# The first layer's query bias moved from TensorE to VectorE, and the adapter's first product split over the two column halves of the array

## The chip, the cores and the metric

One core of one Trainium2 chip runs the whole program. The metric is the device time of one execution in microseconds, the median over several runs. Before the change it is 1704.53 us (3 runs, 1703.83 to 1711.43).

## What is computed

x is 64 sequences of 128 tokens by 256 features; ctx has the same shape. Two layers follow each other, each a cross attention and a feed-forward part, all with a residual:

```
x = x + attention0(layernorm(x), ctx)     # 16 heads of 16, biases b_q, b_k, b_v, b_o, a mask
x = x + relu(layernorm(x) @ Wq1.T + b1) @ Wq2 + b2      # ternary weights, 1024 hidden
x = x + attention1(layernorm(x), ctx)     # no biases, keys masked by a length
x = x + base(layernorm(x)) + adapter(layernorm(x))
```

The two lines that the change touches are

```
query = q @ w_q + b_q                                    # attention0
a = relu(x @ Wa_down[idx] + ba_down[idx])                # adapter: 256 -> 64, idx chosen for each sequence
```

idx is one of 8 experts, the one whose autoencoder rebuilds the sequence with the smallest loss. Wa_down[idx] is 256 by 64, and a second product takes a (64 wide) back to 256.

## The kernel before

The 64 sequences are taken in 32 pairs. A pair is 256 tokens (T). The work on one pair is cut into several dozen steps, and `at(t, o)` says that a step with offset o is done for pair p at slot t = 16p + o. The order is written out by hand, once for each engine, as the body of a loop over t: in the steady state each engine runs, in 16 slots, pieces of five or six different pairs. Every engine works its own list strictly in order, and semaphores (the class `Signal`) hold an instruction until another engine has done its part. So a wait in the middle of a list holds everything behind it.

The parts that matter here:

- `queries(0, p)` (TensorE, offset -5) computes the transposed queries of the first layer into bank "q0" of psD: for each half m of the 256 features two float32 matmuls (k = 0, 1) of 128x128 by 256 tokens, and then one bf16 matmul that adds the bias: `bqr` holds b_q as three bf16 parts (high, middle, low) in rows 0, 32 and 64, zeros elsewhere, and the moving operand `anyb` is 1 for a token that has any allowed key and 0 for the others. A float32 matmul is two records in the trace.
- `high(0, 0, p)` (ScalarE, offset -6, line 620) copies the 512 columns of q0 to float16. `low(0, 0, p)` (VectorE, line 832) writes the rest, q0 minus that copy, as a second float16 tile. `spill` and `stack` (SyncE's queue) send both to DRAM and back as the stacked operand `qs` of the score products.
- The score products use two banks. `scores` (line 1165) writes psS, and VectorE's `maximum` takes the row maxima (line 850 or 858) before the next one may write. `scores_t` (line 1177) writes psX, and ScalarE's `exps` (line 629) must have read it before the next `scores_t`. Both are done eight times for each pair and layer.
- `down(p)` (TensorE, offset 76, line 1259) is the adapter's first product: for each of the two sequences b two float32 matmuls (k = 0, 1) of 128x128 by 128 tokens. The stationary operand is `adapter[:, b, k*R:k*R+128]`, so only the first 64 of its 128 columns are the weights wanted; the lower 64 partitions of the result are not used. `a_relus` (ScalarE, line 680) adds the bias, applies relu and writes `aT`; `up(p)` multiplies on.
- At the start VectorE splits b_q into its three parts in a chain of small instructions (lines 958 to 965). TensorE waits for the last of them before its first product, and VectorE does them ahead of its first statistics.

The orders around the change, in one round of 16 slots: TensorE does scores_t(0, ., 4), scores(1, ., 2), queries(0), scores_t(0, ., 5), scores(1, ., 3), down, scores_t(0, ., 6), scores(1, ., 4), mix(0, ., 0), up. ScalarE does exps(0, ., 4), high(0, 0), exps(0, ., 5), a_relus, h_highs, exps(0, ., 6). VectorE does maximum(1, ., 2), statistics(3), maximum(1, ., 3), low(0, 0), split_max, maximum(1, ., 4). The down beside queries(0, p) belongs to pair p - 5.

Of the kernel before, what the change touches and what calls it, by code (L numbers as in the profile page):

```python
# [8 lines left out]
F32 = mybir.dt.float32  # L9
F16 = mybir.dt.float16  # L10
BF16 = mybir.dt.bfloat16
# [16 lines left out]
R = 64  # L28
# [68 lines left out]
def build(nc, x, lens, mask, mask_t, wq0, bq0, wk0, bk0, wv0, bv0, wo0, bo0, w1t, b1, w2t, b2,  # L97
          wq1, wk1, wv1, wo1, w_base, wd1, bd1, wd2, bd2, adapters, ctx_in, out):
    with ExitStack() as ctx:
        def sb(name, shape, dt):  # L100
            return ctx.enter_context(nc.sbuf_tensor(name, shape, dt))
# [4 lines left out]
        def sem(name):  # L106
            return ctx.enter_context(nc.semaphore(name))

        def signal(name, per=1):
            return Signal(sem(name), per)  # L110
# [11 lines left out]
        wd1s = sb("wd1s", [P, KD, E, R], F32)  # L122
        wd2s = sb("wd2s", [P, E // 2, D], F32)
        bks = sb("bks", [P, KD], F32)
        bqr = sb("bqr", [65, D], BF16)
        bvb = sb("bvb", [P, D], F32)
        bob = sb("bob", [P, D], F32)
        b2b = sb("b2b", [P, D], F32)
# [62 lines left out]

        w1_ld = dif[:].rearrange("p e k t -> p (e k t)")
        w2_ld = hhl[:].rearrange("p a k t -> p (a k t)").bitcast(F32)
        bq_ld = work[0:65, 0, 0]
        bq_rest = work[0:65, 0, 1]
        bq_part = xs16[0:65, 0, 0].bitcast(BF16)

        S = pb("psS")
        X = pb("psX")
# [58 lines left out]
        best_loss = signal("best_loss", PB)  # L258
        expert_found = signal("expert_found", PB)
        any_row = signal("any_row")  # L260
        keep_ready = signal("keep_ready")
        all_col = signal("all_col")

# [19 lines left out]
        w_early, w_late, ffn_w_loaded = sem("w_early"), sem("w_late"), sem("ffn_w_loaded")  # L283
        len_loaded, len_stored = sem("len_loaded"), sem("len_stored")
        consts_set, consts_ready = sem("consts_set"), sem("consts_ready")
        bq_zero, bq_steps = sem("bq_zero"), sem("bq_steps")
        len_steps, rows_set, dve_set = sem("len_steps"), sem("rows_set"), sem("dve_set")
        q_rows_set = sem("q_rows_set")
        gamma_part, gamma_sum, quant = sem("gamma_part"), sem("gamma_sum"), sem("quant")
# [7 lines left out]
        def rows(w):  # L297
            return w.rearrange("(k p) n -> p k n", p=P)

        def col(b):  # L300
            return b.rearrange("(k p) -> p k", p=P)

        def everywhere(b):
            return b.rearrange("(a n) -> a n", a=1).to_broadcast([P, D])

        EARLY = [(wk[0][:], rows(wk0)), (bks[:], col(bk0)), (wq[0][:], rows(wq0)), (bob[:], everywhere(bo0)),
                 (wv[0][:], rows(wv0)), (bvb[:], everywhere(bv0))]
        EARLY += [(bq_ld[32 * k:32 * k + 1], bq0.rearrange("(a n) -> a n", a=1)) for k in range(3)]
        LATE = [(wo[0][:], rows(wo0)), (b2b[:], everywhere(b2)), (b1s[:], col(b1)), (wk[1][:], rows(wk1)),
                (wq[1][:], rows(wq1)), (wv[1][:], rows(wv1)), (wo[1][:], rows(wo1)), (wb[:], rows(w_base)),  # L310
                (bd1s[:], bd1.rearrange("(m e) r -> (e r) m", e=2))]
# [7 lines left out]
        def _(sp):  # L319
# [71 lines left out]

            load(0, True)
            with nc.allow_non_contiguous_dma(reason="biases, one or a few for each partition, once"):
                sp.wait_ge(bq_zero, 1)
                for dst, src in EARLY:
                    sp.dma_start(dst, src).then_inc(w_early, 16)
                sp.wait_ge(rows_set, 1)
                sp.dma_start(const_dram, const_rows[:]).then_inc(len_stored, 16)
                sp.dma_start(w1_ld.rearrange("p (k f) -> p k f", k=KD), rows(w1t)).then_inc(ffn_w_loaded, 16)
                sp.dma_start(w2_ld.rearrange("p (k d) -> p k d", k=KF), rows(w2t)).then_inc(ffn_w_loaded, 16)  # L400
                sp.dma_start(lens_c[:], lens.rearrange("(n a) -> n a", a=1)).then_inc(len_loaded, 16)
                sp.dma_start(lens_r[:], lens.rearrange("(a n) -> a n", a=1).to_broadcast([P, B])).then_inc(len_loaded, 16)
# [39 lines left out]

        @block.gpsimd
        def _(pool):
            nc.gpsimd.memset(work[0:65, 0, 0], 0.0).then_inc(bq_zero, 1)
            nc.gpsimd.memset(ident[:], 0.0).then_inc(consts_set, 1)
            nc.gpsimd.memset(ones[:], 1.0).then_inc(consts_ready, 1)
            nc.gpsimd.memset(onesb[:], 1.0).then_inc(consts_ready, 1)
# [141 lines left out]
        def _(act):  # L590
# [15 lines left out]
                nc.scalar.activation(dst, src, ACT.Copy).then_inc(xT_copied[s].sem, 1)  # L606

            def high(l, j, p):
                (k_ready if j else q_ready)[l].done(act, p)
                if p:  # L610
                    act.wait_ge(scr_written[l][j], 16 * p)
                src = bank[f"{'qk'[j]}{l}"]
                sig = (k_high if j else q_high)[l]
                if l == 0 and j:
                    for m in range(KD):
                        ins = nc.scalar.activation(packed[l][j][:, 0, m], src[:, m * T:m * T + T], ACT.Identity,
                                                   bias=bks[:, m:m + 1])
                    ins.then_inc(sig.sem, 1)
                else:
                    nc.scalar.activation(packed[l][j][:, 0].rearrange("p m t -> p (m t)"), src[:], ACT.Copy)\  # L620
                        .then_inc(sig.sem, 1)
# [53 lines left out]
            def a_relus(p):  # L675
                down_ready.done(act, p)
                up_ready.done(act, p - 1)
                act.wait_ge(gathered, 16 * PB * (p + 1))
                for b in range(PB):
                    nc.scalar.activation(aT[0:R, b * P:b * P + P], bank["down"][0:R, b * P:b * P + P], ACT.Relu,  # L680
                                         bias=adapter[0:R, b, AW - 1:AW]).then_inc(a_relu.sem, 1)

            act.wait_ge(w_early, 16 * len(EARLY))
            for t in range(FIRST, END):
# [85 lines left out]
        def _(dve):  # L770
# [39 lines left out]

            def any_rows(p):
                cnt_ready.done(dve, p)
                q_ready[0].done(dve, p - 1)
                src = bank["cnt"][:, 0:T]
                nc.vector.tensor_scalar(anyb[:], src, P - 0.5, None, ALU.is_lt).then_inc(any_row.sem, 1)
                masked.done(dve, p - 2)
                nc.vector.scalar_tensor_tensor(out=keep[:, p % 2].rearrange("p b t -> p (b t)"), in0=src, scalar=P - 0.5,
                                               in1=mtb[:].rearrange("p b t -> p (b t)"), op0=ALU.is_gt,
                                               op1=ALU.is_ge).then_inc(keep_ready.sem, 1)

            def low(l, j, p):
                (k_high if j else q_high)[l].done(dve, p)
# [124 lines left out]
                nc.vector.tensor_tensor(blk, bank["up"][:], blk, ALU.add).then_inc(y_ready.sem, 1)  # L947

            nc.vector.memset(const_rows[:], 0.0).then_inc(rows_set, 1)
            nc.vector.memset(bqr[:], 0.0).then_inc(bq_steps, 1)  # L950
            for l in range(2):
                nc.vector.memset(v2[l][:], 1.0).then_inc(dve_set, 1)
            nc.vector.memset(aT[R:R + 2, :], 1.0).then_inc(dve_set, 1)
# [1 line left out]
                .then_inc(rows_set, 1)  # L955
            dve.wait_ge(dve_set, 3)
            dve.wait_ge(w_early, 16 * len(EARLY))
            nc.vector.tensor_copy(bq_part, bq_ld).then_inc(bq_steps, 1)
            for n in range(3):
                dve.wait_ge(bq_steps, 3 * n + 2)  # L960
                nc.vector.tensor_copy(bqr[32 * n:32 * n + 1], bq_part[32 * n:32 * n + 1]).then_inc(bq_steps, 1)  # L961
                if n < 2:
                    nc.vector.tensor_tensor(bq_rest, bq_rest if n else bq_ld, bq_part, ALU.subtract).then_inc(bq_steps, 1)
                    dve.wait_ge(bq_steps, 3 * n + 4)
                    nc.vector.tensor_copy(bq_part, bq_rest).then_inc(bq_steps, 1)
            dve.wait_ge(consts_ready, 4)
            for t in range(FIRST, END):
                for p in at(t, 64):
# [74 lines left out]
                    maximum(1, p, 2)  # L1043
                for p in at(t, 58):
                    statistics(3, p)
                for p in at(t, 43):
                    maximum(1, p, 3)
                for p in at(t, -5):
# [42 lines left out]
        def _(pe):  # L1091
# [39 lines left out]
            def queries(l, p):  # L1131
                dst = dense(f"q{l}", q_low[l], p)
                xT_copied[2 * l].done(pe, p)
                src = (xT2 if l else xT0)
                if l == 0:
                    any_row.done(pe, p)
                for m in range(KD):
                    for k in range(KD):
                        ins = nc.tensor.matmul(dst[:, m * T:m * T + T], wq[l][:, k, m * P:m * P + P], src[:, k],  # L1139
                                               start=(k == 0), stop=(l == 1 and k == KD - 1))  # L1140
                    if l == 0:
                        ins = nc.tensor.matmul(dst[:, m * T:m * T + T], bqr[:, m * P:m * P + P], anyb[0:65],
                                               start=False, stop=True)
                ins.then_inc(q_ready[l].sem, 1)

            def values(l, p):
# [107 lines left out]
            def down(p):  # L1254
                dst = dense("down", a_relu, p)
                pe.wait_ge(gathered, 16 * PB * (p + 1))
                for b in range(PB):
                    for k in range(KD):
                        ins = nc.tensor.matmul(dst[:, b * P:b * P + P], adapter[:, b, k * R:k * R + P],
                                               xT3[:, p % 2, k, b * P:b * P + P], start=(k == 0), stop=(k == KD - 1))  # L1260
                ins.then_inc(down_ready.sem, 1)

# [10 lines left out]

            pe.wait_ge(w_early, 16 * len(EARLY))
            pe.wait_ge(consts_ready, 4)
            pe.wait_ge(bq_steps, 9)
            for t in range(FIRST, END):
                for p in at(t, 64):
                    reconstruct(p, 1)
# [140 lines left out]
def lay_out_adapters(wa_down, wa_up, ba_up, b_base, ba_down):  # L1420
    a = np.zeros((E, P, AW), np.float32)
    for k in range(KD):
        a[:, :, k * R:k * R + R] = wa_down[:, k * P:k * P + P, :]
    a[:, 0:R, KD * R:KD * R + D] = wa_up
    a[:, R, KD * R:KD * R + D] = ba_up
    a[:, R + 1, KD * R:KD * R + D] = b_base
    a[:, 0:R, AW - 1] = ba_down
    return a


# [25 lines left out]
```

## Time and profile before

| | before |
|---|---|
| median of 3 runs | 1704.53 us |
| the profiled execution | 1706.53 us |
| its span, first to last instruction | 1704.7 us |
| TensorE matmul busy | 1554.4 us (91%), 15136 records |
| VectorE busy | 1271.5 us (75%) |
| ScalarE busy | 912.5 us (54%) |
| GpSimd busy | 1098.4 us (64%) |
| bias matmuls, line 1142 | 17.9 us, 64 records |
| down, line 1259 | 37.3 us, 256 records |
| idle time of ScalarE before line 620, released by line 1142 | 49.7 us |

All times are of one execution under the profiler. Busy times of TensorE overlap a little: the end of a matmul is modelled, and the next one starts before it; the distance from one start to the next is the time that a piece really takes. In rows of the timeline the columns are start, duration (both us), engine, line, operation, what it writes and reads, and how many of its kind were merged into the row; in square brackets stands the idle time of the engine just before, and what ended it.

### The profile page before, as it was taken

Reading aid. Unit: us, or ns where it says so; the run is one execution under the profiler, and the core shown is the slowest. Engines: PE = TensorE matmul, PEld = TensorE weight load, DVE = VectorE, ACT = ScalarE, POOL = GpSimd, SP = SyncE. Lnnn points to the kernel's source line nnn. Section 1 sums busy time; section 2 is a strip of 40 time slices with the busy share of each in tenths; the row PEclk is TensorE's granted clock in tenths of the full one; section 3 lists DMA queues with packets and bytes.
Section 4 is the critical chain, followed back from the end, with each engine's and each line's share of the span. In section 5 each row is a group of like instructions: output and inputs, shape, how many; then the busy total and the mean of one; then the engine's idle time right before and its main releaser. Section 6 shows DMA issues by size and latency. Waiting matters only on the chain.

```text
span 1704.7 us, 43831 instructions
## 1 busy us (share of the span) xinstructions
PE 1554.4 (91%) x15136; PEld 1282.7 (75%) x15136; DVE 1271.5 (75%) x5086; ACT 912.5 (54%) x2465; POOL 1098.4 (64%) x1198
## 2 busy tenths in 40 slices
PE   2567999999999999999999999999999999999875
PEld 1356788888888887888888888888888888877654
DVE  6446778888777788887777888877777888876542
ACT  0133556655555566555555566555555665555532
POOL 4377777666667766667677766666677667666200
PEclk7689999999999999999999999999999999999977
DMA  8446565656566655565666555556656565643311
GB/s 194 77 74 90 83 101 98 96 95 95 96 105 96 107 94 96 94 91 95 104 104 99 95 96 99 92 94 102 106 92 103 95 96 96 94 77 55 54 29 31
DMA packets 286212, 157.23 MB, mean 92 GB/s; under 512 B 38820, under 2 KB 281640, under 8 KB 285992
## 3 DMA queue, kind: packets, MB, share of 16 engines
q1 hardware_dynamic: 285992, 154.44, 56.0%
q8 instruction: 121, 1.98, 0.6%
q14 instruction: 99, 0.81, 0.2%
HBM read 111.36 MB, written 41.96 MB: 90 GB/s over the span
## 4 chain that ended last, share of the span: by engine, by line
PE 45%; DVE 24%; DMA 12%; issue 9%; SPq 7%; POOL 2%; ACT 1%; POOLq 0%; DVEq 0%; ACTq 0%
DMA qs<-scr 10%; DVE dif L924 7%; DVE dump L858 7%; PE psD L1234 6%; PE psD L1223 6%; SPq L375 4%; PE psS L1165 4%; PE psD L1202 4%; PE psD L1139 4%; PE psD L1268 3%; PE psD L1215 3%; PE psX L1177 3%; PE psD L1244 3%; SPq L359 2%; PE psV L1190 2%
## 5 line engine op out<-in xcount | busy, mean ns | idle before, releaser
L629 ACT ACTIVATE pT<-psX 128x512 f32<-128x512 f32 x512 | 304.9, 595 | 289.4 <-PE psX L1177 289.2
L522 POOL TENSOR_TENSOR pT<-pT,keep 128x512 f32<-128x512 f32 x256 | 318.6, 1271 | 5.5 <-ACT pT L629 5.5
L507 POOL TENSOR_SCALAR xn<-xr,mv,rstd 128x256 f32<-128x256 f32 x256 | 311.4, 1224 | 10.1
L481 POOL TENSOR_SCALAR veps<-mv 128x2 f32<-128x2 f32 x128 | 29.2, 228 | 405.6 <-DVE mv L803 403.1
L1165 PE MATMUL psS<-ks,qs 65*128 65x128 f16 x2048 | 203.4, 222 | 68.4 <-DMA qs<-scr 50.4
L850 DVE TENSOR_REDUCE mx<-psS 128x4 f32<-128x512 f32 x256 | 173.9, 679 | 119.4 <-PE psS L1165 119.4
L858 DVE CUSTOM_DVE_ANT_0 dump<-psS,bias 128x128 bf16<-128x128 f32 x1024 | 234.1, 285 | 34.2 <-PE psS L1165 31.6
L673 ACT ACTIVATE dif<-dif 128x256 f32<-128x256 f32 x512 | 208.6, 411 | 49.8 <-DVE dif L924 47.9
L924 DVE SCALAR_TENSOR_TENSOR dif<-psD,bd2s,xT 128x256 f32<-128x256 f32 x512 | 213.7, 471 | 21.1 <-PE psD L1244 21.1
L1177 PE MATMUL psX<-qs,ks 67*128 67x128 f16 x2048 | 199.7, 219 | 28.8 <-DMA qs<-mrows 18.5
L1165 PEld LDWEIGHTS psS<-ks,qs 65*128 65x128 f16 x2048 | 136.8, 98 | 114.9 <-issue 70.6
L527 POOL TENSOR_TENSOR hhl<-work,hhl 128x512 f16<-128x512 f32 x128 | 148.1, 1158 | 108.4 <-ACT hhl L659 108.1
L1177 PEld LDWEIGHTS psX<-qs,ks 67*128 67x128 f16 x2048 | 141.4, 97 | 92.2 <-issue 40.0
L1244 PE MATMUL psD<-hd,wd2s 64*128 64x256 f32 x1024 | 145.7, 404 | 2.3 <-DVE dif L924 2.3
L653 ACT ACTIVATE work<-psD,b1s 128x256 f32<-128x256 f32 x256 | 107.8, 475 | 71.2 <-PE psD L1215 60.1
L1190 PE MATMUL psV<-pT,v 128*32 128x128 f32 x4096 | 140.1, 278 | 5.2 <-POOL pT L522 3.4
L1127 PE MATMUL psD<-ctxT,wk 128*128 128x256 f32 x512 | 124.6, 387 | 13.3 <-DVE bqr L961 13.3
L1202 PE MATMUL psD<-wo,attT 128*128 128x256 f32 x512 | 130.8, 401 | 3.7 <-DVE attT L893 3.7
L1215 PE MATMUL psD<-xs,w1q 128*128 128x256 f16 x1024 | 132.9, 272 | 1.3 <-DVE xs L906 1.3
L1139 PE MATMUL psD<-xT,wq 128*128 128x256 f32 x512 | 131.2, 392 | 0.7 <-issue 0.7
L1150 PE MATMUL psD<-wv,ctxT 128*128 128x256 f32 x512 | 130.4, 400 | 0.0
L1223 PE MATMUL psD<-w2q,hhl 128*128 128x256 f16 x1024 | 122.0, 273 | 0.5 <-POOL hhl L527 0.5
(103 smaller groups left out, 3006.7 us busy)
## 6 DMA issues: line engine op xcount, KB each, us to landing
scr<-packed SPq DMA_DIRECT2D x128, 256.0 KB, 2.4
ks<-scr SPq DMA_DIRECT2D x256, 128.0 KB, 5.3
qs<-scr SPq DMA_DIRECT2D x256, 128.0 KB, 4.4
adapter<-in_adapters SPq DMA_DIRECT2D x64, 192.5 KB, 3.7
xr<-in_x SPq DMA_DIRECT2D x32, 256.0 KB, 2.8
ctxT<-in_ctx SPq DMA_DIRECT2D x32, 256.0 KB, 3.0
qs<-mrows SPq DMA_DIRECT2D x512, 2.0 KB
out_y<-xr SPq DMA_DIRECT2D x32, 256.0 KB, 7.2
```

Of the source, the lines that this page charges most:

```text
L507: nc.gpsimd.tensor_scalar(xn[:, XN[s], b], xr[:, p % NX, b], mv[:, s, b, 0:1], rstd[:, s, b:b + 1], ALU.subtract, ALU.mult).then_inc(norme ...
L522: nc.gpsimd.tensor_tensor(blk, blk, keep[:, p % 2, j // 4].unsqueeze(1).to_broadcast([P, 4, P]), ALU.mult).then_inc(masked.sem, 1)
L629: nc.scalar.activation(pT[:, j], X[:], ACT.Exp, scale=SCALE).then_inc(exp_done[l].sem, 1)
L673: nc.scalar.activation(blk, blk, ACT.Square, accum_out=acc[:, e, b:b + 1]).then_inc(squared.sem, 1)
L858: ins = nc.vector.tensor_tensor_reduce(out=dump[:, a], in0=S[:, a * P:a * P + P], in1=bias0[:, p % 2, b], scale=1.0, scalar=-3e38, op0=ALU ...
L924: nc.vector.scalar_tensor_tensor(out=dif[:, e % 4, k], in0=bank[f"rec{e}"][:, k * T:k * T + T], scalar=bd2s[:, e, k:k + 1], in1=xT3[:, p % ...
L1139: ins = nc.tensor.matmul(dst[:, m * T:m * T + T], wq[l][:, k, m * P:m * P + P], src[:, k], start=(k == 0), stop=(l == 1 and k == KD - 1))
L1165: ins = nc.tensor.matmul(S[:, a * P:a * P + P], qs[0:MASK_ROW + 1, r, h, t0:t0 + P], ks[0:MASK_ROW + 1, r, h, t0:t0 + P], start=True, stop ...
L1177: ins = nc.tensor.matmul(X[:, a * P:a * P + P], ks[0:ROWS, r, h, t0:t0 + P], qs[0:ROWS, r, h, t0:t0 + P], start=True, stop=True)
L1202: ins = nc.tensor.matmul(dst[:, b * D:b * D + D], attT[:, l, b, k], wo[l][:, k], start=(k == 0), stop=(k == KD - 1))
L1223: ins = nc.tensor.matmul(dst[:, b * D:b * D + D], hhl[:, n % 2, n // 2, b * P:b * P + P], w2q[:, n // 2], start=(n == 0), stop=(n == 2 * K ...
L1244: ins = nc.tensor.matmul(dst[s][:, k * T:k * T + T], wd2s[half, m, k * P:k * P + P], hd[half, m], start=True, stop=True)
```

## The change

`queries(0, p)` has only its eight float32 records; the two bias matmuls are gone, and so are `bqr`, its start-up chain, and the wait of TensorE for `any_row`. A new step of VectorE, `bias_q(p)` at offset -5 between statistics(3) and maximum(1, ., 3), waits for the queries and adds b_q times `anyb` to q0 in place, in PSUM, in two instructions of 128x256. `high(0, 0, p)` waits for this step instead of for the queries. `down` takes 64 columns for each sequence, writes sequence 0 to partitions 0 to 63 and sequence 1 to partitions 64 to 127, and does both sequences for k = 0 and then both for k = 1.

```
-        bqr = sb("bqr", [65, D], BF16)
+        bqs = sb("bqs", [P, KD], F32)
...
-        EARLY = [(wk[0][:], rows(wk0)), (bks[:], col(bk0)), (wq[0][:], rows(wq0)), (bob[:], everywhere(bo0)),
-                 (wv[0][:], rows(wv0)), (bvb[:], everywhere(bv0))]
-        EARLY += [(bq_ld[32 * k:32 * k + 1], bq0.rearrange("(a n) -> a n", a=1)) for k in range(3)]
+        EARLY = [(wk[0][:], rows(wk0)), (bks[:], col(bk0)), (wq[0][:], rows(wq0)), (bqs[:], col(bq0)),
+                 (bob[:], everywhere(bo0)), (wv[0][:], rows(wv0)), (bvb[:], everywhere(bv0))]
...
             def high(l, j, p):
-                (k_ready if j else q_ready)[l].done(act, p)
+                (k_ready[l] if j else q_ready[1] if l else q_biased).done(act, p)
...
-                    nc.scalar.activation(aT[0:R, b * P:b * P + P], bank["down"][0:R, b * P:b * P + P], ACT.Relu,
-                                         bias=adapter[0:R, b, AW - 1:AW]).then_inc(a_relu.sem, 1)
+                    nc.scalar.activation(aT[0:R, b * P:b * P + P], bank["down"][R * b:R * b + R, b * P:b * P + P],
+                                         ACT.Relu, bias=adapter[R * b:R * b + R, b, AW - 1:AW]).then_inc(a_relu.sem, 1)
...
+            def bias_q(p):
+                q_ready[0].done(dve, p)
+                any_row.done(dve, p)
+                for m in range(KD):
+                    part = bank["q0"][:, m * T:m * T + T]
+                    ins = nc.vector.scalar_tensor_tensor(out=part, in0=anyb[:], scalar=bqs[:, m:m + 1], in1=part,
+                                                         op0=ALU.mult, op1=ALU.add)
+                ins.then_inc(q_biased.sem, 1)
...
                 for p in at(t, 58):
                     statistics(3, p)
+                for p in at(t, -5):
+                    bias_q(p)
                 for p in at(t, 43):
                     maximum(1, p, 3)
...
-                if l == 0:
-                    any_row.done(pe, p)
...
-                                               start=(k == 0), stop=(l == 1 and k == KD - 1))
-                    if l == 0:
-                        ins = nc.tensor.matmul(dst[:, m * T:m * T + T], bqr[:, m * P:m * P + P], anyb[0:65],
-                                               start=False, stop=True)
+                                               start=(k == 0), stop=(k == KD - 1))
...
-                for b in range(PB):
-                    for k in range(KD):
-                        ins = nc.tensor.matmul(dst[:, b * P:b * P + P], adapter[:, b, k * R:k * R + P],
+                for k in range(KD):
+                    for b in range(PB):
+                        ins = nc.tensor.matmul(dst[R * b:R * b + R, b * P:b * P + P], adapter[:, b, k * R:k * R + R],
                                                xT3[:, p % 2, k, b * P:b * P + P], start=(k == 0), stop=(k == KD - 1))
...
-            pe.wait_ge(bq_steps, 9)
```

The adapters' table in DRAM gets a second copy of its bias column, in rows 64 to 127.

## Rows read from the trace of the kernel before

**Rows 1.** Busy time by stretch: us, each engine's busy time (count), clock, DMA share, GB/s

```profile
750.00:850.00 100.00, 97.83 (x979) 81.16 (x972) 81.06 (x328) 59.26 (x160) 69.84 (x77) 1.00 0.60 96
```

**Rows 2.** Waits of TensorE from 250 to 1500 us: total us, times, longest

```profile
PE psS L1165 <- DMA qs<-scr: 15.6, 25, 1.1
PE psX L1177 <- DMA qs<-mrows: 12.6, 26, 0.6
```

**Rows 3.** Chain of waits from 850 to 900 us: start, us, what

```profile
854.80 0.22 DVE mrows L872
...
859.10 5.65 DMA qs<-scr
...
864.88 0.38 PE psS L1165 x4
...
887.01 1.66 DVE dif L924 x4
```

**Rows 4.** Timeline of TensorE around queries(0) and down, in the steady state

```profile
821.93 0.28 PE L1142 MATMUL psD<-anyb,bqr 65*128 65x256 bf16 x1
822.05 1.03 PE L1139 MATMUL psD<-xT,wq 128*128 128x256 f32 x4
822.91 0.27 PE L1142 MATMUL psD<-anyb,bqr 65*128 65x256 bf16 x1
823.03 0.39 PE L1177 MATMUL psX<-qs,ks 67*128 67x128 f16 x4
...
823.47 1.11 PE L1259 MATMUL psD<-xT,adapter 128*128 128x128 f32 x8
824.42 0.39 PE L1177 MATMUL psX<-qs,ks 67*128 67x128 f16 x4
824.65 0.39 PE L1165 MATMUL psS<-ks,qs 65*128 65x128 f16 x4
824.96 1.08 PE L1190 MATMUL psV<-pT,v 128*32 128x128 f32 x32
825.98 1.13 PE L1268 MATMUL psD<-wb,xT 128*128 128x256 f32 x4
```

**Rows 5.** Timeline of ScalarE in the same stretch

```profile
823.22 0.60 ACT L620 ACTIVATE packed<-psD 128x512 f16<-128x512 f32 x1 [1.63 <-PE psD L1142]
...
823.72 0.59 ACT L629 ACTIVATE pT<-psX 128x512 f32<-128x512 f32 x1
```

**Rows 6.** Timeline of VectorE in the same stretch

```profile
822.63 0.30 DVE L803 BATCH_NORM_AGGREGATE mv<-stats 128x2 f32<-128x6 f32 x2
...
823.68 0.69 DVE L850 TENSOR_REDUCE mx<-psS 128x4 f32<-128x512 f32 x1 [0.74 <-PE psS L1165]
```

**Rows 7.** Timeline of VectorE, pairs of two-tensor instructions of 128x256 from PSUM

```profile
860.01 0.72 DVE L840 TENSOR_TENSOR v<-psD,bvb 128x256 f32<-128x256 f32 x2
...
862.79 0.87 DVE L827 SCALAR_TENSOR_TENSOR packed<-psD,bks,packed 128x256 f16<-128x256 f32 x2
```

**Rows 8.** Timeline of the fourth pair's queries, before the first down

```profile
151.20 0.60 ACT L620 ACTIVATE packed<-psD 128x512 f16<-128x512 f32 x1 [0.43 <-PE psD L1142]
...
152.34 0.40 PE L1177 MATMUL psX<-qs,ks 67*128 67x128 f16 x4 [0.73 <-ACT pT L629]
```

**Rows 9.** Chain of waits at the third pair

```profile
108.68 4.91 DMA scr<-packed
```

**Rows 10.** Timeline of the first 30 us: VectorE, TensorE, ScalarE

```profile
10.58 0.29 DVE L958 CAST xs<-work 65x256 bf16<-65x256 f32 x1 [0.53 <-DMA work<-in_bq]
...
13.09 0.75 DVE L799 BATCH_NORM_STATS2 stats<-xr 128x6 f32<-128x256 f32 x2
...
22.30 2.28 DVE L1075 TENSOR_REDUCE gam<-hhl 128x1 f32<-128x2048 f32 x1
...
25.20 0.60 ACT L620 ACTIVATE packed<-psD 128x512 f16<-128x512 f32 x1 [3.94 <-PE psD L1142]
```

**Rows 11.** Timeline of TensorE near the end, the last pair's down

```profile
1693.51 2.08 PE L1259 MATMUL psD<-xT,adapter 128*128 128x128 f32 x8 [5.00 <-DMA adapter<-in_adapters]
```

More of the change, by code:

```diff
@@ L193, in build @@
         w2_ld = hhl[:].rearrange("p a k t -> p (a k t)").bitcast(F32)
-        bq_ld = work[0:65, 0, 0]
-        bq_rest = work[0:65, 0, 1]
-        bq_part = xs16[0:65, 0, 0].bitcast(BF16)
         S = pb("psS")
@@ L260, in build @@
         any_row = signal("any_row")
+        q_biased = signal("q_biased")
         keep_ready = signal("keep_ready")
@@ L285, in build @@
         consts_set, consts_ready = sem("consts_set"), sem("consts_ready")
-        bq_zero, bq_steps = sem("bq_zero"), sem("bq_steps")
         len_steps, rows_set, dve_set = sem("len_steps"), sem("rows_set"), sem("dve_set")
@@ L393, in _ @@
             with nc.allow_non_contiguous_dma(reason="biases, one or a few for each partition, once"):
-                sp.wait_ge(bq_zero, 1)
                 for dst, src in EARLY:
@@ L444, in _ @@
         def _(pool):
-            nc.gpsimd.memset(work[0:65, 0, 0], 0.0).then_inc(bq_zero, 1)
             nc.gpsimd.memset(ident[:], 0.0).then_inc(consts_set, 1)
@@ L812, in any_rows @@
                 cnt_ready.done(dve, p)
-                q_ready[0].done(dve, p - 1)
+                q_biased.done(dve, p - 1)
                 src = bank["cnt"][:, 0:T]
@@ L949, in _ @@
             nc.vector.memset(const_rows[:], 0.0).then_inc(rows_set, 1)
-            nc.vector.memset(bqr[:], 0.0).then_inc(bq_steps, 1)
             for l in range(2):
@@ L957, in _ @@
             dve.wait_ge(w_early, 16 * len(EARLY))
[L958 to L965, printed above, removed]
             dve.wait_ge(consts_ready, 4)
@@ L1427, in lay_out_adapters @@
     a[:, 0:R, AW - 1] = ba_down
+    a[:, R:2 * R, AW - 1] = ba_down
     return a
```

## The prediction, made before the changed kernel was run

> **What bounds the kernel now.** I read busy time by stretch first, then TensorE's waits in the steady state, then the chain of waits, and then the timeline around the change. In a stretch of 100 us TensorE is busy for 97.8, VectorE for 81, ScalarE for 59, at the full granted clock [rows 1]. From 250 to 1500 us TensorE waits for two things in each round of 16 slots, both DMAs: 15.6 us in 25 waits and 12.6 us in 26 [rows 2]. That is 26 rounds of about 48 us with 1.1 us of waiting in each, and no wait for ScalarE. The chain shows where these waits come from: VectorE's maxima end at 855.0, SyncE issues, a DMA of 5.65 us lands, TensorE starts at 864.9 and runs without a gap until 887.0, where VectorE, which had been waiting, takes over [rows 3]. VectorE then works through a full list until the next round's maxima. So the round is a loop: about 22 us of TensorE, then VectorE, SyncE, a DMA. The queries and down lie in TensorE's part (821.0 to 824.4 in the round before [rows 4]). A delay or a gain there moves VectorE's part, the DMA and the next round.
>
> **The bias matmuls.** Each costs the distance to the next start: 821.93 to 822.05 and 822.91 to 823.03, so 0.12 us each and 0.24 us a round off TensorE [rows 4].
>
> **The step on VectorE.** Two scalar_tensor_tensor of 128x256, one operand in PSUM. The same instruction in this shape, with its result in SBUF, takes 0.87 us for a pair; the simpler two-operand form takes 0.72 [rows 7]. A result in PSUM is shown nowhere in this size. I take 0.87, as that is the same operation; the bounds are 0.72 and 1.1, the latter for two that don't overlap at all with some room for the write. VectorE itself can afford it: its statistics end at 822.93, and it then stood idle for 0.74 us before the next maximum at 823.68 [rows 6]. The step fits there but for 0.13 us. It is no load on VectorE that I fear, but the place of the step in ScalarE's path.
>
> The Trainium skill ("VectorE: DVE Perf Modes", "The TRN2 errata") puts an operation from PSUM at 120 + 256 cycles of 0.96 GHz, 0.39 us. By that figure the pair would be 0.78 us, between my two rows; the sum would come out 2 us lower, and the row of the same operation decides.
>
> **The wait that this adds.** ScalarE works strictly in order: high(0, 0), exps(0, ., 5), a_relus, h_highs. High used to start 0.04 us after the modelled end of the queries (822.91 + 0.27 = 823.18, start 823.22), the next exps 0.50 later at 823.72, ending at 824.31 [rows 4, 5]. TensorE, after scores_t, scores and down, came to scores_t(0, ., 6) at 824.42 right behind down: it needs the bank that exps reads. It arrived 0.11 us after exps had ended, so there is nearly no slack here. Now follow the change, in the same round:
> - queries end at 823.18 - 0.24 = 822.94;
> - VectorE has just finished its statistics and starts 0.04 later, 822.98; the pair ends at 823.85;
> - high starts at 823.89, exps at 824.39, exps ends at 824.98;
> - TensorE starts scores_t(0, ., 6) 0.06 later, the distance seen where it does wait for exps (151.20 + 0.49 + 0.59 = 152.28 against 152.34 [rows 8]): 825.04.
>
> Against 824.42 that is 0.62 us later in each round. In place of two matmuls TensorE gets a wait of over one microsecond. That such a wait stands on TensorE's path and isn't hidden is seen in an early pair: where down doesn't yet lie between, TensorE waits 0.73 us at the same place for the same exps behind the same high [rows 8]. Behind TensorE's wait stand scores(1, ., 4), mix, up and everything down to 887.0, and VectorE waits for them. low(0, 0) and its spill come some 0.3 us later; they are needed only in the following round's first scores and have many microseconds.
>
> With the pair at 0.72 the delay is 0.47, with 1.1 it is 0.85. To break even the pair would have to take 0.25 us, less than one instruction.
>
> **Down.** It takes 0.95 us now (823.47 to 824.42). Mix, with four columns of tiles side by side, issues 32 pieces of the same 128 columns of moving data in 1.02 us (824.96 to 825.98), a quarter of the time a full piece needs [rows 4]; so two side by side should give about 0.5 us for down, and 0.4 to 0.45 saved. Were halves not to run side by side, nothing is saved. But down is finished, either way, before TensorE comes to the wait for exps: at 824.2 or at 823.75, with the wait ending at 825.04. In 27 rounds the saving goes wholly into that wait and is worth nothing. It counts only where there are no queries(0) any more, in the last five pairs: 1.0 us in the last one, which runs at the half clock (2.08 us for eight pieces) on the path to the end [rows 11], and about 0.7 in all for the others. Total -1.7 us, between 0 and -3.
>
> The Trainium skill ("TensorEngine Tiling (Array Packing)", "Key Properties") says that a change of the tiling mode drains the array, and down now has one that its neighbours lack. The trace agrees for mix: 0.31 us from the start of the scores ahead of it to its own start, where 0.23 is the usual step (824.42 to 824.65) [rows 4]. Drained twice, down would save 0.1 to 0.2 us less; in the 27 rounds this, too, would vanish in the wait.
>
> **Start.** The split of b_q goes: VectorE's first statistics move from 13.09 to about 10.6 us, and with them all that leads to the first queries. But the first high now waits for VectorE, whose big reductions for the ternary weights end at 24.6 and can move up only as their load allows; high was at 25.2 [rows 10]. I take half of the gain, -1.2 us (bounds 0 and -2.5). The next pair is limited by SyncE; pairs 2 to 4 have the queries' spill on the chain directly (108.68 [rows 9]), 0.6 us each, +1.8 (bounds 0 and 3).
>
> **Sum.** 27 rounds (pairs 5 to 31, those whose queries lie beside a down) x 0.62 = 16.7; + 1.8 - 1.2 - 1.7 = +15.6 us. On the profiled execution, 1706.5 us, that is 1722.1. This execution is 2.0 us above the median of the runs, 1704.5, so the median should be **1720.1 us**, 0.9% slower. With the bounds of the pair alone the 27 rounds give 12.7 or 23.0, so 1716 to 1726; with the other bounds 1713 to 1730.
>
> **Rivals.**
> - *The delay is made good by the DMA waits (faster).* TensorE has 1.1 us of waiting later in each round. If VectorE's and SyncE's part does not really hang on this stretch of TensorE, the DMAs land when they do now and TensorE runs into them with less waiting: per round -0.24 - 0.45 of work, + 1.3 of new wait (823.75 to 825.04), - 1.1 of old waits = -0.5 us; times 27 -13.5, with the edges -14.6: 1690 us. It decides if VectorE's part starts at the same distance from the DMA as now. For it: those waits exist, in every round. Against: the chain has VectorE waiting for TensorE at 887.0. 14%.
> - *Half of it is made good (no change).* Only the wait for mrows (12.6 us in all) is absorbed, or the hand-overs are shorter than I take: +0.1 to 0.3 a round, 1707 us with the edges. For it: the two waits have different sources. 17%.
> - *The step is slower than I take (slower still).* PSUM written and read in one bank, or the step late because the statistics are late: the pair at 1.1 or a start 0.25 late, 0.87 a round, 1727 us. For it: no row has a PSUM result of this size. 12%.
> - *The halves don't run side by side.* No effect in the rounds; the time rises by 1.7 to 1722. It goes with any of the above and shows in down's own row.
>
> **Chances and range.** The forecast has 57%. 0.5% (8.5 us) is what a measurement can tell from no change. The slower cases are the forecast and the third rival, 69%, less the forecast's low tail; the faster ones are the first rival and a little of the second: 15%; within 0.5%: 18%; slower: 67%. The range 1700 to 1730 leaves out the first rival and little else.
>
> **What would show it.** In the changed profile: TensorE has a wait at line 1177 for ScalarE's exps of about 1.2 us in each round, and its matmul busy time is down by some 17 us for the bias and 14 or so for down. ScalarE's idle time before the high copy is released by VectorE's new line, about 0.7 us longer each. The new line has 64 instructions of 0.45 to 0.5 us. The DMA waits stay near 1.1 us a round. Down's eight records span 0.5 to 0.6 us. I am wrong if TensorE has no wait at line 1177 after down, if the DMA waits shrink by as much as the new one grows, or if the round is not about 0.6 us longer.

## The result: 0.8% slower, as forecast, by one wait of TensorE

| | before | changed |
|---|---|---|
| median, us (7 runs each) | 1708.97 | 1722.35 |
| ratio, 95% interval | | 1.0083, 1.0066 to 1.0099 |
| span of the profiled execution, us | 1704.7 | 1718.6 |
| once more, beside other runs of before | 1706.22 | 1719.15, ratio 1.0071 (1.0052 to 1.0090) |

The forecast was a ratio of 1.0092 and 1720.1 us, 15.6 us more than before. Measured are 13.4 us more between the medians and 13.9 between the spans; the 1720.1 was counted from a median of 1704.53 us over three runs, which over seven is 1708.97, so the differences are what compares. The line of busy times from the changed kernel's page:

```profile
PE 1543.5 (90%) x15072; PEld 1264.3 (74%) x15072; DVE 1295.8 (75%) x5141; ACT 918.6 (53%) x2465; POOL 1097.9 (64%) x1197
```

TensorE has 11 us less to do and VectorE 24 us more, and the kernel is 14 us longer. TensorE's waits from 250 to 1500 us in the changed kernel, to be set against [rows 2] (total us, times, longest):

```profile
PE psX L1168 <- ACT pT L623: 26.5, 25, 1.3
PE psS L1156 <- DMA qs<-scr: 14.8, 25, 1.3
PE psX L1168 <- DMA qs<-mrows: 12.1, 25, 0.7
```

The two DMA waits are what they were (26.9 us in 25 rounds, 1.08 each; before 28.2 in 26, 1.08 each). The first row is new: 1.06 us in every round, for ScalarE's exps. The timeline of the changed kernel around it, TensorE first, answers to [rows 4]:

```profile
825.71 1.95 PE L1133 MATMUL psD<-xT,wq 128*128 128x256 f32 x8
827.49 0.39 PE L1168 MATMUL psX<-qs,ks 67*128 67x128 f16 x4
827.72 0.39 PE L1156 MATMUL psS<-ks,qs 65*128 65x128 f16 x4
828.04 0.66 PE L1250 MATMUL psD<-xT,adapter 128*64 128x128 f32 x8
829.75 0.40 PE L1168 MATMUL psX<-qs,ks 67*128 67x128 f16 x4 [1.05 <-ACT pT L623]
```

then VectorE and ScalarE in the same stretch, to be set against [rows 5, 6]:

```profile
827.33 0.30 DVE L797 BATCH_NORM_AGGREGATE mv<-stats 128x2 f32<-128x6 f32 x2
827.70 0.88 DVE L820 SCALAR_TENSOR_TENSOR psD<-anyb,bqs,psD 128x256 f32<-128x256 bf16 x2
828.48 0.68 DVE L853 TENSOR_REDUCE mx<-psS 128x4 f32<-128x512 f32 x1
...
828.61 0.60 ACT L614 ACTIVATE packed<-psD 128x512 f16<-128x512 f32 x1 [2.21 <-DVE psD L820]
829.10 0.59 ACT L623 ACTIVATE pT<-psX 128x512 f32<-128x512 f32 x1
```

Read it from the top: the queries end (modelled) at 827.66, the step runs 827.70 to 828.58, high starts at 828.61, exps at 829.10, ends at 829.69, and TensorE goes on at 829.75. From the first query matmul to this scores_t it is 4.04 us; before it was 3.40 (821.02, a row earlier than those shown, to 824.42). That is 0.64 us, where 0.62 had been worked out. The chain of waits of the changed kernel now leaves TensorE at this place and comes back:

```profile
825.87 1.80 PE psD L1133 x8
827.67 0.03 issue
827.70 0.89 DVE psD L820 x2
...
829.10 0.60 ACT pT L623
829.70 0.04 issue
829.75 0.40 PE psX L1168 x4
...
843.86 1.66 DVE dif L927 x4
```

The last row is VectorE's part of the loop, which still begins where TensorE ends its own [rows 3].

**Where the 13.9 us between the two spans lie.** I take the start of each pair's down as the mark of a round. From the program's start to the first down: 242.08 us before, 241.62 changed, -0.5. The next 26 rounds: 1257.66 and 1273.16 us, +15.5, that is 48.37 against 48.97 us a round. The rest: 204.96 and 203.82 us (spans less the last mark), -1.1; this stretch holds one more of the waits, so without it it is 1.7 shorter. The last down's eight pieces take 1.12 us by their records, where [rows 11] has 2.08:

```profile
1707.77 1.12 PE L1250 MATMUL psD<-xT,adapter 128*64 128x128 f32 x8 [5.17 <-DMA adapter<-in_adapters]
```

That is not 1.0 us of the whole, though. From the start of this down the program runs for another 10.80 us, and 11.15 before: behind it the granted clock came back to full at 1700.6 us in the trace of before, and in the changed kernel's it stayed at half to the end. So 0.35 us lie here. Where the rest of the 1.7 comes from is not shown, and it is no more than profiles of one kernel differ by: the stretch behind the 27th mark is 205.7 us in one profile of the bias-only kernel (see the experiments) and 203.3 in the other.

### The profile page after: what moved, and what is told of

Its sections match the earlier page's. It is cut to its first block, busy times and chain, and to the rows that moved or that the text cites. A ratio compares the mean times of both kernels' runs of the same rounds, so it can differ in the third digit from the quotient of the medians.

```text
span 1718.6 us, 43787 instructions
## 1 busy us (share of the span) xinstructions
PE 1543.5 (90%) x15072; PEld 1264.3 (74%) x15072; DVE 1295.8 (75%) x5141; ACT 918.6 (53%) x2465; POOL 1097.9 (64%) x1197
## 4 chain that ended last, share of the span: by engine, by line
PE 41%; DVE 26%; DMA 12%; issue 10%; SPq 7%; ACT 2%; POOL 1%; POOLq 0%; DVEq 0%; ACTq 0%
DMA qs<-scr 11%; DVE dif L927 8%; DVE dump L861 7%; PE psD L1225 6%; PE psD L1214 6%; SPq L371 4%; PE psD L1133 4%; PE psD L1193 4%; PE psS L1156 4%; PE psD L1259 3%; PE psD L1206 3%; SPq L355 3%; PE psX L1168 3%; PE psD L1235 2%; DVE otok L884 2%
```

## Experiments

The ratios are to runs of the kernel before on the same chip, with their 95% intervals. The round is from the profile: the start of the first down to that of the 27th, over 26. How far ratios taken on different chips may be compared is said with the bias-only kernel below.

| kernel | ratio | round, us |
|---|---|---|
| before | 1 | 48.37 |
| changed | 1.0083 (1.0066 to 1.0099) | 48.97 |
| changed, once more | 1.0071 (1.0052 to 1.0090) | 48.94 |
| bias on VectorE only | 1.0055 (1.0040 to 1.0070) | 49.01 |
| bias on VectorE only, once more | 1.0090 (1.0068 to 1.0111) | 48.95 |
| halves of down only | 0.9993 (0.9981 to 1.0005) | 48.33 |
| changed, high moved | 0.9960 (0.9942 to 0.9978) | 48.25 |
| changed, step doubled | 1.0458 (1.0438 to 1.0478) | 51.26 |
| changed, high and step moved | 0.9911 (0.9896 to 0.9927) | 47.81 |
| changed, no bias | 0.9930 (0.9915 to 0.9945) | 48.09 |
| changed, one instruction more | 1.0251 (1.0236 to 1.0267) | 49.82 |
| both moved, down as before | 0.9964 (0.9950 to 0.9978) | 48.04 |
| both moved, no bias | 0.9901 (0.9885 to 0.9917) | 47.87 |
| before, high moved | 1.0004 (0.9992 to 1.0016) | 48.37 |

### Each half of the change alone

Bias only:

```
-                for k in range(KD):
-                    for b in range(PB):
-                        ins = nc.tensor.matmul(dst[R * b:R * b + R, b * P:b * P + P], adapter[:, b, k * R:k * R + R],
+                for b in range(PB):
+                    for k in range(KD):
+                        ins = nc.tensor.matmul(dst[:, b * P:b * P + P], adapter[:, b, k * R:k * R + P],
```

> The bias on VectorE, down as before. Theory A (the whole loss is one wait of TensorE: scores_t behind exps, behind high, behind the new step of VectorE; down's saving is swallowed by it): the rounds are as long as in the changed kernel, and only the last down is slower again, so +1 us on the changed kernel, ratio to before 1.009 (1.007 to 1.011); TensorE's wait for exps in each round shrinks from 1.05 to about 0.65 us. Theory B (part of the loss comes from down, from draining the array twice or from its rows on the upper partitions): clearly below the changed kernel, 1.004 or less.

```profile
829.73 1.11 PE L1250 MATMUL psD<-xT,adapter 128*128 128x128 f32 x8
831.54 0.40 PE L1168 MATMUL psX<-qs,ks 67*128 67x128 f16 x4 [0.70 <-ACT pT L623]
```

The round is as long as the changed kernel's; the wait is 0.70 instead of 1.05 us, as down fills the rest of it. All of the loss is the bias's. The timed ratio, 1.0055, was below theory A's range (1.007 to 1.011), though, and above theory B's (1.004 or less). Both kernels were therefore run once more, side by side on one chip:

> The changed kernel itself, on one chip and beside the same runs of the kernel before as the bias-only kernel, whose rounds were as long in the profile (49.01 against 48.97 us) but whose timed ratio came out at 1.0055 against 1.0083. Theory A: the two are equal within 0.1%, apart from 1 us at the end, and the difference was one of chips and runs: here 1.0055 to 1.0085 for both. Theory K (the changed kernel's longer wait, 1.05 us against 0.70, costs TensorE its clock in some rounds of some runs): 0.2% or more above the bias-only kernel, with a lower granted clock.

> The bias-only kernel once more, beside the changed kernel. Theory A: within 0.1% of it. Theory K: 0.2% or more below it, 1.0055.

The changed kernel came out at 1.0071 (1.0052 to 1.0090), the bias-only one at 1.0090 (1.0068 to 1.0111), 1.7 us above it, with rounds of 48.94 and 48.95 us. So the first difference was one between runs, and theory K falls. It also shows what a ratio is worth here: one kernel came out at 1.0055 on one chip and at 1.0090 on another, a distance that the intervals do not cover. Differences of 0.3% between ratios from different chips are therefore not read below; the rounds decide.

Halves only: the edit of down put into the kernel before, with the bias matmuls kept.

> The bias matmuls as before, down by halves. Theory A: TensorE reaches scores_t 0.4 us earlier, but exps, which ended 0.11 us before TensorE came, holds it; a round is 0.05 to 0.1 us shorter, 27 rounds -2 us, the end -1.3, ratio 0.998 (0.997 to 0.999), and the trace has a new wait for exps of about 0.3 us in each round. Theory C (down is on the path by its own length): -0.4 us a round, ratio 0.993. Theory B: above 1.

```profile
822.33 0.66 PE L1259 MATMUL psD<-xT,adapter 128*64 128x128 f32 x8
823.13 0.40 PE L1177 MATMUL psX<-qs,ks 67*128 67x128 f16 x4
```

No change that can be measured. The next scores_t starts 0.80 us after down; it was 0.95 before [rows 4], and where nothing holds it (next section) it is 0.59. The round is 0.04 us shorter. The wait shows not at the matmuls but at their weight loads, for which the waits from 250 to 1500 us list exps as releaser of 18.1 us in 51 waits, against 8.6 in 26 before (those stand at another place of the round): 25 new waits of 0.38 us, about theory A's 0.3.

### Out of ScalarE's way, then out of VectorE's

High behind exps(0, ., 5):

```
-                for p in at(t, -6):
-                    high(0, 0, p)
                 for p in at(t, 11):
                     exps(0, p, 5)
+                for p in at(t, -5):
+                    high(0, 0, p)
```

> The changed kernel with one step of ScalarE's list moved: high(0, 0) behind exps(0, ., 5) instead of ahead of it. Theory A: exps no longer waits for VectorE, TensorE finds the bank free right behind down, and both savings come through: 0.24 + about 0.35 us a round less than before, 27 rounds -16, edges -2: ratio 0.989 (0.987 to 0.992). Theory D (VectorE's 0.88 us more in each round is what costs, wherever ScalarE waits): stays within 0.3% of the changed kernel, 1.008.

```profile
822.08 0.66 PE L1250 MATMUL psD<-xT,adapter 128*64 128x128 f32 x8
822.67 0.40 PE L1168 MATMUL psX<-qs,ks 67*128 67x128 f16 x4
823.27 0.23 PEld L1156 LDWEIGHTS psS<-ks,qs 65*128 65x128 f16 x4 [0.37 <-DVE mx L853]
823.27 0.40 PE L1156 MATMUL psS<-ks,qs 65*128 65x128 f16 x4 [0.20 <-DVE mx L853]
```

```profile
821.74 0.88 DVE L820 SCALAR_TENSOR_TENSOR psD<-anyb,bqs,psD 128x256 f32<-128x256 bf16 x2
822.53 0.68 DVE L853 TENSOR_REDUCE mx<-psS 128x4 f32<-128x512 f32 x1
```

Neither theory's number came: 0.996. The wait for exps is gone, but only 0.12 us a round are gained. The rows of the two engines show why. The step also stands ahead of maximum(1, ., 3), so this ends at 823.21, and scores(1, ., 4) needs the bank that it reads. The wait in brackets, 0.20, counts from the modelled end of the matmuls ahead; the weight load (PEld) waits 0.37, and from scores_t to scores it is 0.60 us (822.67 to 823.27) where 0.23 is usual. So 0.37 us are lost here, as much as down had saved (0.95 to 0.59). The step had two things queued behind it, one on each engine; the larger had hidden the smaller. This was missing in my account.

Both moved: besides, high goes behind a_relus as well, and

```
-                for p in at(t, -5):
-                    bias_q(p)
                 for p in at(t, 43):
                     maximum(1, p, 3)
+                for p in at(t, -5):
+                    bias_q(p)
```

> The changed kernel with two steps moved: on VectorE the bias step behind maximum(1, ., 3) instead of ahead of it, on ScalarE high(0, 0) behind exps(0, ., 5) and a_relus. Moving high alone shortened the round by 0.12 us against before and left a new wait of 0.2 us for maximum(1, ., 3), which stands behind the bias step. Theory A2 (the step costs only through what is queued behind it, on both engines: exps on ScalarE, maximum on VectorE): now neither wait is left, 0.24 + 0.36 = 0.6 us a round off, 27 rounds -16, edges -2, ratio to before 0.989 (0.987 to 0.992). Theory D2 (0.88 us more work on VectorE in each round shows somewhere in its own part of the loop): 0.995 or above.

```profile
813.25 1.95 PE L1133 MATMUL psD<-xT,wq 128*128 128x256 f32 x8
...
815.58 0.66 PE L1250 MATMUL psD<-xT,adapter 128*64 128x128 f32 x8
816.17 0.40 PE L1168 MATMUL psX<-qs,ks 67*128 67x128 f16 x4
816.43 0.40 PE L1156 MATMUL psS<-ks,qs 65*128 65x128 f16 x4
```

From the queries to scores_t it is 2.92 us (3.40 before), and no wait stands behind it. The round is 0.56 us shorter than before the change, where 0.60 was expected. That this is so close is in part luck: 0.48 of it are on this path, and some 0.08 are DMA waits that came out shorter (26.2 us from 250 to 1500 us, 28.2 before), which I had not counted. The ratio, 0.9911, lies in theory A2's range, and the kernel is 0.9% faster than before and 1.7% faster than the changed one. Of all the kernels here that leave nothing out of the computation this is the fastest.

Three controls belong to it. First, the same without the bias step:

> The kernel with both steps moved, without the bias step; the first layer's query bias is left out of the computation. Theory A2 (with nothing waiting behind it the step costs nothing, VectorE having idle time there): same round as with the step, 47.8 us, ratio to before 0.990 to 0.992. Theory D2 (VectorE's load costs a part even so): 0.2 us a round or more below it, 0.987 or less.

0.9901 against 0.9911, rounds of 47.87 and 47.81 us. In this place 64 instructions, 31 us of VectorE's time (64 x 0.486), cost nothing that can be measured. Second, the order alone in the kernel before:

> The kernel before, with high(0, 0) behind exps(0, ., 5) and a_relus on ScalarE, nothing else changed. Theory A: exps had ended 0.11 us before TensorE came, so there was no wait to remove: no change, 0.999 to 1.001. If the order alone brings something, then part of what the kernel with both steps moved gains is not the change's: 0.998 or less.

1.0004. Third, both moved and down as before:

> As the kernel with both steps moved, but with down as before the change. With no wait for exps behind it, down counts by its length: 0.36 us a round more than with the halves, 27 rounds +10, the end +1.3, ratio to before 0.995 to 0.997, 0.6 to 0.7% above the kernel with both steps moved. If the halves bring nothing even without the wait, the two are the same.

0.9964, inside the range given. The halves are worth 0.23 us a round (48.04 - 47.81); I had 0.36. The rows say where the rest is: down takes 0.36 us less (0.59 to the next start, before 0.95), but it starts 0.32 us after the scores ahead of it instead of 0.22 (823.25 to 823.47), so 0.26 is left.

### The price of the step by its length

No bias at all, with ScalarE's and VectorE's order as in the changed kernel:

> The changed kernel without the bias step; the first layer's query bias is left out of the computation, high(0, 0) waits for the queries alone. Theory A: the queries end 0.24 us earlier, so exps ends 0.24 earlier and TensorE, which comes 0.6 earlier, still waits for it: the round is 0.3 us shorter than before, ratio 0.994 (0.992 to 0.996), and the trace keeps a wait for exps of some 0.3 us. Against the changed kernel 0.9 us a round less for a step of 0.88. Theory C (the matmuls count by their own length): 0.6 us a round, 0.989.

0.9930, a round of 48.09 us: 0.28 below before, 0.88 below the changed kernel. So the round pays for the step in full, microsecond for microsecond. The wait for exps that is left shows, as with the halves alone, at the weight loads: 18.4 us in 52 waits from 250 to 1500 us.

Twice the step (two more instructions, and in a further kernel one more, ahead of it; this is the doubled form):

```
+                for m in range(KD):
+                    nc.vector.scalar_tensor_tensor(out=spare[:, m], in0=anyb[:], scalar=bqs[:, m:m + 1],
+                                                   in1=bank["q0"][:, m * T:m * T + T], op0=ALU.mult, op1=ALU.add)
                 for m in range(KD):
                     part = bank["q0"][:, m * T:m * T + T]
```

> The changed kernel with two more instructions of the same kind and size ahead of the step, written to a tile of SBUF that nothing reads. Theory A: the step is 0.82 us longer and TensorE's wait grows by as much, in 27 rounds and in some of the first: +22 to +25 us on the changed kernel, ratio to before 1.022 (1.020 to 1.025); the DMA waits stay at 1.1 us a round. Theory E (a part of every delay is made good by the DMA waits): +10 to +15 us, and the DMA waits shrink.

```profile
858.77 0.54 PE L1172 MATMUL psX<-qs,ks 67*128 67x128 f16 x4 [1.84 <-ACT pT L624]
859.10 0.63 PE L1160 MATMUL psS<-ks,qs 65*128 65x128 f16 x4
859.67 1.93 PE L1185 MATMUL psV<-pT,v 128*32 128x128 f32 x32
```

The busy times of this kernel in stretches (columns as in [rows 1]; the third number from the end is the clock that TensorE was granted, 1.00 being the full 2.4 GHz):

```profile
857.00:858.00 1.00, 0.00 (x0) 0.00 (x0) 1.00 (x3) 0.37 (x1) 0.84 (x2) 1.00 1.08 90
858.00:859.00 1.00, 0.23 (x4) 0.23 (x5) 0.93 (x3) 0.97 (x4) 0.00 (x0) 0.94 0.14 19
859.00:862.00 3.00, 3.00 (x41) 2.30 (x39) 1.45 (x5) 1.57 (x3) 1.86 (x2) 0.50 0.33 92
862.00:863.00 1.00, 1.00 (x5) 0.83 (x5) 0.45 (x2) 0.00 (x0) 1.00 (x2) 0.85 0.04 4
```

Far more than any theory had: 1.0458, +2.29 us a round on the changed kernel instead of 0.82. The wait is 1.84 us, 0.79 more than in the changed kernel, as expected. The other 1.5 us are TensorE at half its clock (1.2 instead of 2.4 GHz) for some 3 us right behind the wait: the mix takes 1.93 us instead of 1.08. The clock fell in 24 of the 26 rounds. They last 51.39 us on average, and the two others 49.51 and 49.75, which is near what theory A had for all of them. One instruction instead of two:

> The changed kernel with one more instruction of the same kind ahead of the step, half of what the doubled step had. There the round grew by 2.3 us for 0.82 us of work, 0.8 of it the wait itself and 1.5 from TensorE at half clock for some 3 us after a wait of 1.84. Theory F (the clock falls only after the longer wait): the wait is 1.45 us, TensorE keeps its clock, +0.41 us a round, +12 us on the changed kernel, ratio to before 1.015 to 1.017. Theory G (the clock falls here too): +1.9 us a round, 1.038 or more, and the mix behind the wait takes about 1.9 us instead of 1.08. Theory H (the cost of the step is steeper than its length, without the clock): between them, with the mix at 1.08.

```profile
838.95 0.40 PE L1172 MATMUL psX<-qs,ks 67*128 67x128 f16 x4 [1.44 <-ACT pT L624]
...
888.60 0.40 PE L1172 MATMUL psX<-qs,ks 67*128 67x128 f16 x4 [1.45 <-ACT pT L624]
...
890.16 1.98 PE L1263 MATMUL psD<-wb,xT 128*128 128x256 f32 x4
```

1.0251, between F and G, and for a reason that neither had: with a wait of 1.45 us the clock falls in some rounds and not in others. Of the 26 rounds of the profiled execution, the fastest of the five, 18 last 48.7 to 50.0 us, on average 49.33, 0.36 above the changed kernel, and 8 last 50.5 to 51.5, on average 50.90. What tells the two kinds apart is not shown. The row at 890.16 is in one of the second kind (the same four records took 1.13 at full clock [rows 4]; the granted clock from 890 to 894 is 0.57).

## Why the prediction held, point by point

- **The wait.** Right in its place, its releaser and its size: 1.05 us where I had 1.2 to 1.3 (down saved less than I took, so TensorE came to the wait later), and the round 0.60 us longer where I had 0.62. Doubling, dropping and moving the step each confirm it.
- **The step's length.** 0.88 us for the pair, 0.486 each: the row of the same operation with its result in SBUF (0.87 [rows 7], 0.476 each) was the right one, and a result in PSUM costs 0.01 us more. The maximum behind the pair starts 0.78 us after it (827.70 to 828.48), but ScalarE waits for the end, so the path pays 0.88. The Trainium skill ("VectorE: DVE Perf Modes", "The TRN2 errata") has 120 + 256 cycles of 0.96 GHz for an operation from PSUM to SBUF, by which the estimate was 0.39 us. Here, with the result in PSUM, that agrees with the distance from start to start, 0.78 us for two, and not with the time that the path pays.
- **Down.** The saving was indeed swallowed by the wait, to 0.04 us a round when alone. The halves do run side by side: in the changed kernel's trace the two records of a pair start 0.007 us apart and a pair every 0.109 us (828.197, 828.306, 828.415), where full pieces start one every 0.112. By that down would take 0.49 us, and 0.46 would be saved, as forecast. But it starts 0.10 us late (827.72 to 828.04, where 0.22 to 0.23 is usual), and the scores_t behind it starts 0.21 us after the last pair instead of 0.11 (with high moved, where nothing holds it). The two agree with a drain at each change of the tiling mode, which the Trainium skill states ("TensorEngine Tiling (Array Packing)", "Key Properties"). That leaves 0.26 us, the saving less the 0.1 to 0.2 that the prediction named for it, of which 0.23 was seen in the round where nothing hid it.
- **The bias matmuls.** 0.23 us a round off TensorE: scores_t starts 1.78 us behind the first query matmul, before 2.01. The sign that I gave for this and for down was wrong, though: busy time fell by 11 us, not by 31. I had added up the records' durations, and these overlap with the next ones. Down's eight records span 0.66 us, too, not 0.5 to 0.6.
- **Start.** The first scores start at 35.16 us instead of 37.70, -2.5, the end of my bounds. High moved only from 25.20 to 24.94; the rest came from the spill's DMA, 2.43 us in the chain instead of 4.28. The first pairs then took 2.1 back (I had 1.8). In all -0.5, where I had +0.6. But these are two profiles, and kernels with the same start differ by as much: the first scores of the changed kernel's second profile start at 36.27 us, those of the halves-only kernel, which starts as before, at 36.98, and the first down of the two bias-only profiles, which start as the changed kernel, at 242.49 and 242.85 us, later than before's 242.08. So neither the -0.5 nor its parts are shown.
- **End.** -1.7 without the last wait is the number worked out, but by luck as far as the record goes. I had 1.0 of it from the last down, and 0.35 are there; the halves-only kernel, whose last down is as short (1.12 us), has 204.9 us behind the 27th mark, no less than before the change.
- **The rivals.** The DMA waits did not give anything back (1.08 us a round in both), so the faster rival and the half one fall. The slower rival falls with the step's length and its start, 0.04 us after the queries. The last one falls with the single records of down.
- **What I had not seen.** The second queue behind the step, VectorE's maximum. It changed nothing in the forecast, because the longer wait covered it, but it would have spoiled the obvious repair.

In all, 27 rounds of 0.60 give 16.1 us, where the forecast had 16.7, and the edges -2.2 (start -0.5, end -1.7), where it had -1.1: 13.9 against 15.6. The rounds are what the prediction explains; the edges are small, and not told from the differences between executions. One slip in its sums changes nothing: with all bounds at their lower ends it comes to 1712 us, not 1713.

## What to carry to other kernels

Work that went from a full engine to one with idle time was free here only in the place where nothing that the full engine was about to need stood behind it, on its own engine or behind its consumer. So look up, on each engine of the hand-over, what stands next in the list and who waits for that, and give the new step a place behind what is awaited on both. When one such wait is taken away, the next shorter one shows, so follow all of them before moving anything. A saving on the bounding engine just ahead of a wait is worth only the slack that the wait has, here 0.04 us of 0.26.

## What the runs showed of the hardware that was not expected

A wait of TensorE can cost more than its length. With waits of 1.05 us in each round the granted clock stayed at 1.00 from 250 to 1500 us; with 1.45 us it fell in 8 of 26 rounds; with 1.84 us it fell in 24 of 26, and the mean of that stretch was 0.97. A round with a fall paid about 1.6 us on top (50.90 against 49.33), at half the clock for some 3 us. Why it falls in one round and not in the next is open. The changed kernel's own wait lies below the first of the two that cost the clock, by 0.4 us.
